# A three-layer transformer block: the softmax maxima transposed on VectorE and sent through DRAM, and three orders changed

## What was changed

TensorE no longer transposes the maxima, and its waits for them go too. VectorE transposes them in 32 by 32 blocks from one 128 by 32 tile into another, of which 16 columns hold maxima and 16 zeros, and it does so after the normalization. SyncE stores the blocks to a DRAM scratch tile, waits for the store, and loads them from there into the padded q by four DMAs. ScalarE does the first gelu half after the copy of the transposed x, not before. GpSimd's addition of the next bias waits for the normalization of its slot and, where there is one, that of the next inputs.

```diff
@@ -166,8 +166,8 @@
         xT = ring(2, "xT", [P, KT, P])
         q32 = ring(2, "q32", [P, KT, P])
         k32 = ring(2, "k32", [P, KT, P])
-        nm = ring(2, "nm", [P, H])
-        nmT = ring(2, "nmT", [H, P])
+        nm = ring(2, "nm", [P, 32])
+        nmT = ring(2, "nmT", [P, 32])
         oT = ring(2, "oT", [P, KT, P])
         xres = ring(2, "xres", [P, D])
         hn = ring(2, "hn", [P, D])
@@ -229,7 +229,6 @@
         v_copied = sems("v_copied", 3)
         s_done = sems("s_done", 3)
         max_done = sems("max_done", 3)
-        mt_done = sems("mt_done", 3)
         mt_copied = sems("mt_copied", 3)
         st_done = sems("st_done", 3)
         exp_a_done = sems("exp_a_done", 3)
@@ -251,8 +250,10 @@
         q_padded = sems("q_padded", 3)
         k_padded = sems("k_padded", 3)
         k_ones = sems("k_ones", 3)
+        m_stored = sems("m_stored", 3)
         m_padded = sems("m_padded", 3)
 
+        max_dram = [nc.dram_tensor(f"max_scratch{j}", (P, 32), F32, kind="Internal").ap() for j in range(2)]
         gates_dram = nc.dram_tensor("gates_scratch", (B, 4 * D), F32, kind="Internal").ap()
         block = ctx.enter_context(nc.Block())
 
@@ -273,7 +274,7 @@
         (EXP_COND, COND_PLUS_1, COND_INVERTED, SILU_READY, SILU_TRANSPOSED, SILU_COPIED, MOD_PRODUCTS) = range(1, 8)
         GATES_READY = MOD_PRODUCTS + 2
         ALL_SET = GATES_READY + 2
-        TABLES = 3 + 1 + LAYERS + NMOD
+        TABLES = 3 + 1 + LAYERS + 2 + NMOD
 
         def after(eng, sem_, x):
             if x > 0:
@@ -329,9 +330,11 @@
             def pad_max(slot, n, l):
                 sp.wait_ge(mt_copied[l], n + 1)
                 sp.wait_ge(q_padded[l], 32 * (n + 1))
+                sp.dma_start(max_dram[slot % 2], nmT[slot % 2][:, :]).then_inc(m_stored[l], 16)
+                sp.wait_ge(m_stored[l], 16 * (n + 1))
                 for c in range(C4):
-                    sp.dma_start(qp[l][HD:P:32, c, :].bitcast(F32), nmT[slot % 2][G * c:G * (c + 1), :])\
-                        .then_inc(m_padded[l], 16)
+                    sp.dma_start(qp[l][HD:P:32, c, :].bitcast(F32).rearrange("p (k i) -> p k i", k=4),
+                                 max_dram[slot % 2].rearrange("(k c g) i -> c g k i", k=4, g=G)[c]).then_inc(m_padded[l], 16)
 
             def load_gate(n):
                 after(sp, y_gated, n - 3)
@@ -369,6 +372,8 @@
             nc.gpsimd.memset(ones_row[:, :, :], 1.0).then_inc(modtab_ready, 1)
             for l in range(LAYERS):
                 nc.gpsimd.memset(v[l][:], 0.0).then_inc(modtab_ready, 1)
+            for j in range(2):
+                nc.gpsimd.memset(nm[j][:, :], 0.0).then_inc(modtab_ready, 1)
             pool.wait_ge(cond_loaded, N_COND)
             pool.wait_ge(modtab_ready, TABLES)
 
@@ -395,6 +400,9 @@
                 if l == 0:
                     pool.wait_ge(gate_loaded[n % 4], 16 * (n // 4 + 1))
                 pool.wait_ge(x_ready[l], n + 1)
+                pool.wait_ge(h_ready[l], n + 1)
+                if task_i(slot + 1) is not None:
+                    pool.wait_ge(in_h_ready, task_i(slot + 1) + 1)
                 bias = (gate[n % 4][:, 1, :], rows[:, RCA, :], gate[n % 4][:, 3, :])[l]
                 nc.gpsimd.tensor_tensor(xb[n % 5][:, :], xres[s][:, :], bias, ALU.add).then_inc(xb_ready[l], 1)
 
@@ -482,11 +490,10 @@
                     exps(slot, *task_d(slot))
                 if task_i(slot) is not None:
                     inputs_copy(slot, task_i(slot))
-                if task_fc1(slot) is not None:
-                    gelu(task_fc1(slot), 0)
                 if task_a(slot):
                     transposed_copy(slot, *task_a(slot))
                 if task_fc1(slot) is not None:
+                    gelu(task_fc1(slot), 0)
                     gelu(task_fc1(slot), 1)
 
         @block.vector
@@ -541,16 +548,16 @@
 
             def row_max(slot, n, l):
                 dve.wait_ge(s_done[l], n + 1)
-                after_task(dve, mt_done, task_c(slot - 2))
-                nc.vector.tensor_reduce(nm[slot % 2][:, :].rearrange("p (c g) -> p g c", g=G), x_of, AX.X, ALU.max,
+                nc.vector.tensor_reduce(nm[slot % 2][:, 0:H].rearrange("p (c g) -> p g c", g=G), x_of, AX.X, ALU.max,
                                         negate=True).then_inc(max_done[l], 1)
 
-            def max_copy(slot, n, l):
-                dve.wait_ge(mt_done[l], n + 1)
+            def transpose_max(slot, n, l):
+
+                dve.wait_ge(max_done[l], n + 1)
                 before = task_c(slot - 2)
                 if before:
-                    dve.wait_ge(m_padded[before[1]], 64 * (before[0] + 1))
-                nc.vector.tensor_copy(nmT[slot % 2][:, :], Y1[0:H, 0:P]).then_inc(mt_copied[l], 1)
+                    dve.wait_ge(m_stored[before[1]], 16 * (before[0] + 1))
+                nc.vector.transpose(nmT[slot % 2][:, :], nm[slot % 2][:, :]).then_inc(mt_copied[l], 1)
 
             def residual(slot, n, l):
                 s = slot % 2
@@ -608,10 +615,10 @@
                     residual(slot, *task_a(slot))
                 if task_b(slot):
                     v_copy(slot, *task_b(slot))
-                if task_c(slot):
-                    max_copy(slot, *task_c(slot))
                 if task_a(slot):
                     normalize(slot, *task_a(slot))
+                if task_c(slot):
+                    transpose_max(slot, *task_c(slot))
                 if task_i(slot + 2) is not None:
                     input_stats(task_i(slot + 2))
                 if task_i(slot + 1) is not None and slot > 0:
@@ -719,11 +726,6 @@
                                                    start=True, stop=True)
                 last_op.then_inc(st_done[l], 1)
 
-            def transpose_max(slot, n, l):
-                pe.wait_ge(max_done[l], n + 1)
-                after_task(pe, o_ready, last(task_d, slot - 1))
-                nc.tensor.transpose(Y1[0:H, 0:P], nm[slot % 2][:, :], ident).then_inc(mt_done[l], 1)
-
             def transpose_inputs(slot, n):
                 pe.wait_ge(in_h_ready, n + 1)
                 after_task(pe, k_copied, last(task_b, slot))
@@ -749,7 +751,6 @@
 
             def attend(slot, n, l):
                 pe.wait_ge(v_copied[l], n + 1)
-                after_task(pe, mt_copied, last(task_c, slot))
                 after_task(pe, o_ready, last(task_d, slot - 1))
                 for t, done in ((0, exp_a_done), (1, exp_b_done)):
                     pe.wait_ge(done[l], n + 1)
@@ -807,8 +808,6 @@
                     transpose_inputs(slot, task_i(slot))
                 if task_d(slot):
                     scores_transposed(slot, *task_d(slot))
-                if task_c(slot):
-                    transpose_max(slot, *task_c(slot))
                 if task_i(slot) is not None:
                     transpose_context(slot, task_i(slot))
                 if task_fc1(slot) is not None:
```

## The computation

```python
# layer 0: cross attention, with adaptive layer norms of x and of the context
xq  = (1 + scale_q) * ln(x) + bias_q;  xkv = (1 + scale_kv) * ln(ctx) + bias_kv
x   = x + attend(xq @ Wq + bq, xkv @ Wk + bk, xkv @ Wv + bv) @ Wp + bp
# layer 1: self attention
xm  = ln(x) * (1 + sc_sa) + sh_sa
x   = x + g_sa * (attend(xm @ ..., xm @ ..., xm @ ...) @ sa_proj_w + sa_proj_b)
# layer 2: cross attention with the raw context
x   = x + attend(ln(x) @ q_w + q_b, ctx @ ..., ctx @ ...) @ ca_proj_w + ca_proj_b
# feed-forward
xm  = ln(x) * (1 + sc_ff) + sh_ff
x   = x + g_ff * (gelu(xm @ fc1_w + fc1_b) @ fc2_w + fc2_b)
# attend: softmax(q k^T / 4) v for each of the 16 heads
```

## Where the time went without the edit

| what | value |
|---|---|
| median of 3 runs (range) | 2214.74 us (2214.09 to 2215.74) |
| the profiled execution: its time, its span | 2215.32 us, 2213.2 us |
| mean granted TensorE clock | 0.985 |
| busy TensorE / VectorE / ScalarE / GpSimd | 93% / 66% / 50% / 16% |
| L725, transposes of the maxima on TensorE | 192 of 279 ns, 53.5 us |
| L779, first feed-forward product on TensorE | 2048, 255.3 us |
| L553, copies of the transposed maxima on VectorE | 192 of 279 ns, after 185.5 us of waiting for L725 |
| chain that ended last: TensorE / issue / ScalarE / VectorE | 52% / 26% / 10% / 6% |
| issue to landing: padding of q and k, output store | 2.3 to 2.4 us, 1.8 us |
| one issue of k's padding on SyncE | 0.64 to 0.65 us |
| feed-forward slot of the rows below: end of L747 on TensorE; the two copies of x behind it on ScalarE (L417) | 1116.42 us; 0.82 us |

### One profiled run, no edit

One profiled execution on the slowest core, in us unless ns is written; L12 is line 12 of the kernel. 1 busy time (PEld: TensorE's weight loads), 2 busy tenths in 40 slices (PEclk: granted clock), 3 DMA queues, 4 the chain that ended last, 5 costly groups with the idle time before them and its releaser, 6 DMA issues.

```text
span 2213.2 us, 67234 instructions
## 1 busy us (share of the span) xinstructions
PE 2059.5 (93%) x27146; PEld 1725.5 (78%) x27146; DVE 1453.4 (66%) x2520; ACT 1115.2 (50%) x2433; POOL 343.4 (16%) x587
## 2 busy tenths in 40 slices
PE   4689999999999999999999999999999999999987
PEld 3568888887888888888787888888878878888865
DVE  1366667666667666667666766766666676676653
ACT  0235545555555554555555555555455555555543
POOL 0111111111111111111111111111111111111110
PEclk9689999999999999999999999999999999999998
DMA  5222232222222223222222222322222222222210
GB/s 189 62 76 77 72 86 77 71 81 76 69 81 79 76 72 87 75 72 83 76 70 81 77 73 77 84 76 74 84 76 69 81 77 73 77 82 75 64 49 17
DMA packets 247441, 170.11 MB, mean 77 GB/s; under 512 B 20704, under 2 KB 236960, under 8 KB 247008
## 3 DMA queue, kind: packets, MB, share of 16 engines
q1 hardware_dynamic: 247136, 165.81, 26.4%
HBM read 59.56 MB, written 8.65 MB: 31 GB/s over the span
## 4 chain that ended last, share of the span: by engine, by line
PE 52%; issue 26%; ACT 10%; DVE 6%; POOL 4%; DMA 1%; SPq 0%; POOLq 0%; ACTq 0%; DVEq 0%
PE ps_y L691 11%; PE ps_y L789 10%; PE ps_x L718 6%; PE ps_y L779 5%; PE ps_y L706 5%; PE ps_y L699 5%; ACT L474 3%; PE ps_y L758 3%; ACT prob L465 3%; PE ps_y L763 3%; DVE hn L581 2%; POOL xb L386 2%; ACT hT L474 2%; ACT xT L417 2%; POOL rstd L393 2%
## 5 line engine op out<-in xcount | busy, mean ns | idle before, releaser
L465 ACT ACTIVATE prob<-ps_x 128x1024 f32<-128x1024 f32 x384 | 372.3, 1022 | 529.3 <-PE ps_x L718 529.3
L536 DVE RECIPROCAL rsum<-ps_y 128x256 f32<-128x256 f32 x192 | 337.5, 1758 | 400.1 <-PE ps_y L763 400.1
L545 DVE TENSOR_REDUCE nm<-ps_x 128x16 f32<-128x2048 f32 x192 | 438.3, 2283 | 14.6 <-PE ps_x L676 14.6
L457 ACT ACTIVATE q<-ps_y,cols 128x128 f32<-128x128 f32 x384 | 119.9, 364 | 469.3 <-PE ps_y L691 469.3
L393 POOL TENSOR_TENSOR rstd<-ve,eps_pow 128x1 f32<-128x1 f32 x192 | 104.3, 543 | 1478.0 <-DVE ve L575 1478.0
L691 PE MATMUL ps_y<-xT,w_q 128*128 128x128 f32 x1536 | 225.7, 291 | 34.0 <-ACT xT L417 32.7
L779 PE MATMUL ps_y<-mlpT,w_fc 128*128 128x128 f32 x2048 | 255.3, 279 | 1.0 <-ACT mlpT L417 0.9
L779 PEld LDWEIGHTS ps_y<-mlpT,w_fc 128*128 128x128 f32 x2048 | 249.3, 196 | 4.9 <-ACT mlpT L417 1.5
L789 PE MATMUL ps_y<-w_fc,hT 128*128 128x256 f32 x1024 | 243.1, 380 | 2.5 <-ACT hT L474 2.5
L718 PE MATMUL ps_x<-qp,kp 17*128 17x128 f32 x6144 | 227.3, 284 | 4.2 <-DMA qp<-nmT 1.8
L691 PEld LDWEIGHTS ps_y<-xT,w_q 128*128 128x128 f32 x1536 | 188.8, 194 | 54.0 <-ACT xT L417 41.6
(11 more groups left out here) (77 smaller groups left out, 2682.2 us busy)
## 6 DMA issues: line engine op xcount, KB each, us to landing
gate<-gates_scratch SPq DMA_DIRECT2D x64, 512.0 KB, 3.9
qp<-q SPq DMA_DIRECT2D x192, 128.0 KB, 2.3
kp<-k SPq DMA_DIRECT2D x192, 128.0 KB, 2.3
qp<-q SPq DMA_DIRECT2D x192, 112.0 KB, 2.4
kp<-k SPq DMA_DIRECT2D x192, 112.0 KB, 2.4
qp<-nmT SPq DMA_DIRECT2D x768, 2.0 KB
x_in<-in_x SPq DMA_DIRECT2D x64, 128.0 KB, 2.1
c_in<-in_ctx SPq DMA_DIRECT2D x64, 128.0 KB, 2.2
```

The source lines that it names most:

```text
L465: nc.scalar.activation(prob[:, :, 2 * t:2 * t + 2, :], x_of[:, :, 2 * t:2 * t + 2, :], ACT.Exp, scale=SCALE).then_inc(done[l], 1)
L536: nc.vector.reciprocal(flat(rsum[:, :, :]), Y1[:, D:2 * D]).then_inc(sum_inverted[l], 1)
L545: nc.vector.tensor_reduce(nm[slot % 2][:, :].rearrange("p (c g) -> p g c", g=G), x_of, AX.X, ALU.max, negate=True).then_inc(max_done[l], 1)
```

## Timing with the edit

The kernel now needs 1.9% more time.

The kernel takes 2257.81 us after (2254.54 to 2260.47) and 2215.24 us before in the same comparison: a ratio of 1.0192, with an interval of 1.0174 to 1.021. It is 1.9% slower, where 0.4% faster was forecast.

What follows compares the result with a forecast made beforehand. TensorE, busy 93% of the span, was taken to bound the kernel; -0.35 + 0.25 - 0.12 gave about -0.2 us per three slots, 14 us, less a third for SyncE: 2206 us, range 2176 to 2262 us.

Steps and rivals of the forecast that it cites:

- SyncE's slack is just used up, and I take back a third of the gain: SyncE queue: store, round trip and loads cost 2.5 us a slot against 2.3 us idle, taking back a third of the gain.
- The strongest way to the other side: SyncE queue falls behind, holding transposed scores about 0.5 us in most slots: about 2270 us; slower by over 0.2% had chance 0.37.
- The new order on ScalarE: Feed-forward slot: copy, table load and gelu in sequence delay the projection, eating 0.12 us saved and losing about 0.25 us.
- I count 0.12 us in each of three slots: TensorE's stream: removing 192 transposes of maxima was to save 0.12 us in each slot.
- I expect 0.35 us back: Slot with the input transposes: VectorE normalizes without waiting for the transpose, so TensorE waits 0.35 us less for hn.

## Looking back

### Why the prediction was wrong

The forecast was 2206 us, a gain of 0.4%; the kernel lost 1.9%, to 2257.81 us. Two parts of the change cost the time, and the runs take them apart. The store of the maxima to DRAM with its wait, with ScalarE's orders as before, makes the kernel 1.46% slower (2246.09 us); ScalarE's new order alone, in the kernel before, makes it 1.09% slower (2238.04 us); with neither, and all the rest of the change in place, it takes 2212.41 us against 2212.68 us. Together they cost less than their sum: a period of three slots takes 32.54 us with neither, 32.96 us with the store alone, 32.95 us with ScalarE's order alone, and 33.25 us with both. By time the larger of the two is the store, and it acts mostly through another transfer: when the gate loads bring 4 KB and not 512 KB, with the store in place, 1.25% of loss are left instead of 1.92%, and 0.30% instead of 1.46% with ScalarE's old order.

- **"SyncE's slack is just used up, and I take back a third of the gain": this is the step that failed.** The prediction set the round trip at 2.5 us a slot of the SyncE queue against 2.3 us that the queue had idle. The price was too high: the idle time before the padding of q fell from 448.0 to 92.4 us, 1.85 us a slot (355.6 over 192). But the step priced lateness as time of the queue, and looked for harm only if the queue ran over. What it left out is what a late queue puts next to each other.

  Once in a period the same queue issues the gate load, 512 KB. Before, it went out while the queue waited for q, in the median 2.88 us ahead of the padding. Now the queue gets there later, and the load goes out 0.86 us ahead of it. The paddings then arrive late: the row of ones, which waits for k's arrival, goes out 3.25 us after k's last issue (median), for 2.39 us. The trace's records of DMA packets show the collision (medians of 62 periods): the load's last packet ends 3.16 us after the issue of q's padding, for 0.80 us before, and the padding's first packet begins 1.85 us after that issue, for 1.33 us. In the slot with the input transposes, where k had arrived 1.58 us ahead of the next scores (median), 25 of 61 next scores began with that arrival ("held"), for 3 of 61 before.

  Lateness of the queue and the collision add up. In 24 of 62 periods q's padding was issued over 0.1 us after q was ready, in the median 0.75 us, and 20 of these were held; before, none was late. But lateness alone does little: with the small gate loads 17 of 62 were late, in the median 0.50 us, and 1 of these was held.

  The Trainium skill's page "DMA: Bandwidth & Descriptors", section "Queues, rings and completion order", says that each DMA engine takes the descriptors of a ring in order; the trace agrees, with k's arrival 0.86 us later behind a gate load that was issued 2.02 us nearer. Whether that order alone makes the paddings late, or also a sharing of bandwidth, was not tried, nor was the full load moved to another place.
- **The strongest way to the other side was named wrongly.** It said that the small transfers would take half a microsecond longer than those of k, and hold the transposed scores. The store was quick: the first load went out 1.47 us after the store's issue began (603.70 to 605.17 us in the timeline), and TensorE waited only 5.3 us in the whole run for the loads of the maxima. It was the large old transfer that did the harm, and it held the scores of the next slot, which need the padded q and k.
- **The new order on ScalarE: the mechanism was right, the term too small.** In the feed-forward slot the copies, the table load and the gelu follow one another ahead of the projection, as was said. Forecast was a loss of 0.25 us a period; with this order alone in the kernel before, the wait rose from 0.52 to 0.97 us and the slot from 11.76 to 12.18 us, 0.42 us. The forecast added up the three durations alone, 3.24 us from the end of the transposes of x; in that run the projection began 3.44 us after it (630.47 to 633.91 us), with the hand-overs between the steps. The 0.12 us saved on the transpose, which this loss was to eat first, did not exist either.
- **"I count 0.12 us in each of three slots" for the transposes on TensorE: there was next to nothing to save.** In the first feed-forward slot the transposed scores to the transposes of x took 3.01 us before and 2.99 us after (medians of all such slots: 3.00 and 2.99 us), for the product that followed the removed transpose lasts 2.05 us where it lasted 1.95 us.
- **"I expect 0.35 us back" from the earlier normalization: 0.05 us came.** In the slot with the input transposes TensorE's wait for the normalized x (hn) fell from 0.68 to 0.29 us, as forecast. But the attention behind it then waits for the second exponential, which is tied to the transposed scores and came no earlier. The prediction said in the same breath that the exponentials limit the next matmuls, and still counted the full sum. The slot fell from 9.52 to 9.47 us in the median.

In sum, of the 0.35 and 0.12 us a period that were to be gained 0.08 us came (by the trace with neither the store nor ScalarE's new order), and the two costs, counted at 0.25 us and a third of the gain, were 0.41 and 0.42 us a period, each without the other.

### What to carry to other kernels

Before a round trip is put into a queue that issues everything in order, look at what the queue's idle time kept apart: a large transfer that was issued into an idle stretch moves up against small urgent ones behind it when the stretch is filled, long before the queue is full. Then compare with how far ahead of its use the urgent transfer used to arrive, here 1.58 us. A wait that an engine shows for one operand is not gained by bringing that operand earlier, until the next operand of the same or the next instruction has been looked up; here the exponential, and the gelu that had to leave a bank, took its place at once.

### What was not expected of the hardware

A transpose of 128 by 16 on TensorE cost its stream next to nothing (0.01 us between the medians of all first feed-forward slots). Timeline of the kernel before, 1100 to 1134 us, and of the kernel after, 600 to 640 us (start, duration, instructions):

```profile
1113.03 1.17 PE L718 MATMUL ps_x<-qp,kp 17*128 17x128 f32 x32
1114.13 0.28 PE L725 MATMUL ps_y<-consts,nm 128*16 128x128 f32 x1
1114.25 1.95 PE L779 MATMUL ps_y<-mlpT,w_fc 128*128 128x128 f32 x16
1116.04 0.38 PE L747 MATMUL ps_y<-consts,hn 128*128 128x128 f32 x2
```

```profile
632.27 1.17 PE L725 MATMUL ps_x<-qp,kp 17*128 17x128 f32 x32
633.37 2.05 PE L780 MATMUL ps_y<-mlpT,w_fc 128*128 128x128 f32 x16
635.26 0.38 PE L749 MATMUL ps_y<-consts,hn 128*128 128x128 f32 x2
```

The feed-forward product starts 1.22 us after the transposed scores with the transpose between them, and 1.10 us without it, but takes 0.10 us longer. L725 is the transpose before, and the transposed scores after. So nearly all of the transpose lay in time that passes here in any case between the 17-row scores and the end of the 128-row product; what that time is was not tried.

A store of 16 KB from SBUF to DRAM, waited for, let the next issue go 1.47 us after its own began, less than the 2.36 us between k's last padding issue and the ones in the run with small gate loads.
